# Layer 1's attention: one joint projection, and the mask applied behind the transposes by the vector engine

## The diff under test

The two projections become one: the weights stand side by side in 152 columns, two elements share a PSUM bank, and the bias is added with a 128-row operand whose first row alone counts. GpSimd's product is gone. TensorE transposes E itself; it also transposes the flags, which ScalarE copies out of PSUM; and VectorE multiplies the transposed exponentials by the transposed flags as it takes them out of PSUM (`masked`), in place of ScalarE's copies. In VectorE's list the masks of the third and fourth element stand ahead of the next tile's `waves`.

```diff
@@ -3474,9 +3474,11 @@
...
         st = Stage(nc, ctx, tag)
-        names = ["w_wave", "b_wave", "w_query", "b_query", "kw", "w_se1", "b_se1", "w_se2", "b_se2", "w_out"]
+        names = ["w_z", "b_z", "kw", "w_se1", "b_se1", "w_se2", "b_se2", "w_out"]
         w = {n: st.sb(n, list(dram[f"{tag}_{n}"].shape)) for n in names}
         tab = st.sb("tables", list(dram["wave_tables"].shape))
+        first_row = st.sb("first_row_s", [P, P])
+        WZ = W3 + P
         grid, absgrid, J = tab[:, 0:NS], tab[:, NS:2 * NS], tab[:, 2 * NS:2 * NS + P]
...
@@ -3495,28 +3497,34 @@
...
         E = [st.sb(f"E{j}", [P, H, P]) for j in range(2)]
-        A = [st.sb(f"A{j}", [P, H, P]) for j in range(2)]
         AT = [st.sb(f"AT{j}", [P, H, P]) for j in range(2)]
...
         bn, mv = st.sb("bn", [P, T, 6]), st.sb("mv", [P, T, 2])
-        misc, zw, zq, op, s1p = st.ps("misc", [P, NT]), st.ps("zw", [P, T, W3]), st.ps("zq", [P, T, P]), \
-            st.ps("op", [P, T, P]), st.ps("s1p", [P // 4, NT])
+        misc, zz, op = st.ps("misc", [P, NT]), st.ps("zz", [P, 2, BANK]), st.ps("op", [P, T, P])
+        s1p, ftp = misc[0:P // 4, :], st.ps("ftp", [P, T, P])
+        ft = [st.sb(f"ft{p}", [P, 2, P]) for p in range(2)]
         yp = st.ps("yp", [P, T, P])
...
             "loaded", "once", "consts", "xn_ready", "xt_done", "xt_ready", "z_done", "th_ready", "wave_ready", "wt_ready",
-            "e1_ready", "e1_exp", "dist_ready", "E_ready", "A_ready", "at_done", "at_ready", "pv_done",
+            "e1_ready", "e1_exp", "dist_ready", "E_ready", "ft_done", "ft_ready", "at_done", "at_ready", "pv_done",
             "o_ready", "ot_done", "ot_ready", "s1_done", "s1_ready", "s1_used", "s2_done", "s2_ready", "g_ready",
             "y_done", "yt_ready", "vec_step", "first_step", "last_step")}
-        n_loads = 16 * (len(names) + 1)
+        n_loads = 16 * (len(names) + 2)
         block = ctx.enter_context(nc.Block())
...
             return at * per + extra if i is None else i * (2 * per) + (at * per + extra)
+
+        joint = zz[:, :, 0:2 * WZ].rearrange("p b (t c) -> p b t c", t=2)
+        zw, zq = ([joint[:, b, :, lo:hi] for b in range(2)] for lo, hi in ((0, W3), (W3, WZ)))
+
+        def banked(a, b):
+            return a[:, 2 * b:2 * b + 2, :]
 
...
@@ -3534,6 +3542,7 @@
...
             sp.dma_start(tab[:, :], dram["wave_tables"]).then_inc(s["loaded"], 16)
+            sp.dma_start(first_row[:, :], dram["first_row"]).then_inc(s["loaded"], 16)
             sp.wait_ge(s["loaded"], n_loads)
...
@@ -3563,9 +3572,12 @@
...
 
-                dve.scalar_tensor_tensor(flat(wave), flat(th_w), 1.0, zw[:, :, :].rearrange("p a b -> p (a b)"),
-                                         ALU.add, ALU.mult).then_inc(s["wave_ready"], 1)
-                stt(flat(th_q), flat(th_q), 1.0, zq[:, :, :].rearrange("p a b -> p (a b)"), ALU.add, ALU.mult)
+                for b in range(2):
+                    last = dve.scalar_tensor_tensor(banked(wave, b), banked(th_w, b), 1.0, zw[b], ALU.add, ALU.mult)
+                last.then_inc(s["wave_ready"], 1)
+                for b in range(2):
+                    last = dve.scalar_tensor_tensor(banked(th_q, b), banked(th_q, b), 1.0, zq[b], ALU.add, ALU.mult)
+                link(last)
                 q = flat(th_q).rearrange("p (x d) -> p x d", d=PD)
...
@@ -3631,7 +3643,7 @@
...
                 stt(at[:, :, :], at[:, :, :], -1.0, at[:, :, :], ALU.mult, ALU.max)
-                need(dve, "A_ready", m, T, 2 * p + 2 - T)
+                need(dve, "ft_ready", m, 2, p - 1)
                 ts(hit[:, :, :], where[:, :, :], 0.0, None, ALU.is_ge)
...
@@ -3639,6 +3651,15 @@
...
 
+            def masked(m, t):
+
+                j = t % 2
+                dve.wait_ge(s["ft_ready"], count(m, 2, t // 2 + 1))
+                for a in range(2):
+                    dve.wait_ge(s["at_done"], count(m, 2 * T, 2 * t + a + 1))
+                    dve.tensor_tensor(AT[j][:, 4 * a:4 * a + 4, :], ptp[a][:, :, :], spread(ft[t // 2][:, j, :], 1, 4), ALU.mult)\
+                       .then_inc(s["at_ready"], 1)
+
             def attended(m):
...
@@ -3666,9 +3687,13 @@
...
                 spots(m, 1)
+                masked(m, 0)
                 if previous:
                     residual(before(m))
+                masked(m, 1)
                 sums(m)
+                masked(m, 2)
+                masked(m, 3)
                 if start_next:
...
@@ -3693,27 +3718,6 @@
...
 
-        @block.gpsimd
-        def _(pool):
-            pool.wait_ge(s["consts"], 1)
-
-            def matrix(m, t):
-                j = t % 2
-                pool.wait_ge(s["E_ready"], count(m, T, t + 1))
-                need(pool, "at_done", m, 2 * T, 2 * (t - 1))
-                pool.tensor_tensor(A[j][:, :, :], E[j][:, :, :], spread(flag[t // 2][:, j, :], 1, H), ALU.mult)\
-                    .then_inc(s["A_ready"], 1)
-
-            def tile(m):
-                for t in range(T):
-                    matrix(m, t)
-
-            tile((None, 0))
-            with pool.Fori(0, NI // 2 - 1) as i:
-                tile((i, 1))
-                tile((i, 2))
-            tile((None, NI - 1))
-
         @block.scalar
...
@@ -3731,8 +3735,10 @@
...
                     act.wait_ge(s["z_done"], count(m))
-                    act.activation(th_w[:, :, :], zw[:, :, :], ACT.Tanh, scale=0.5)
-                    act.activation(th_q[:, :, :], zq[:, :, :], ACT.Tanh, scale=0.5).then_inc(s["th_ready"], 1)
+                    for b in range(2):
+                        act.activation(banked(th_w, b), zw[b], ACT.Tanh, scale=0.5)
+                        last = act.activation(banked(th_q, b), zq[b], ACT.Tanh, scale=0.5)
+                    last.then_inc(s["th_ready"], 1)
 
...
@@ -3750,17 +3756,15 @@
...
                 act.wait_ge(s["dist_ready"], count(m, 2, t // 2 + 1))
-                need(act, "A_ready", m, T, t - 1)
+                need(act, "at_done", m, 2 * T, 2 * (t - 1))
                 for h in range(H):
...
 
-            def copies(m, t):
-                j = t % 2
-                for a in range(2):
-                    act.wait_ge(s["at_done"], count(m, 2 * T, 2 * t + a + 1))
-                    act.activation(AT[j][:, 4 * a:4 * a + 4, :], ptp[a][:, :, :], ACT.Copy).then_inc(s["at_ready"], 1)
+            def flags(m, p):
+                act.wait_ge(s["ft_done"], count(m, 2, p + 1))
+                act.activation(ft[p][:, :, :], ftp[:, 2 * p:2 * p + 2, :], ACT.Copy).then_inc(s["ft_ready"], 1)
 
...
@@ -3779,23 +3783,21 @@
...
                 exps(m, 0)
+                flags(m, 0)
                 if start_next:
...
                     finish(before(m), 2)
-                copies(m, 0)
                 if start_next:
...
                 exps(m, 2)
-                copies(m, 1)
+                flags(m, 1)
                 if start_next:
...
                     waves(after(m))
-                copies(m, 2)
-                copies(m, 3)
                 finish(m, 0)
...
@@ -3828,19 +3830,25 @@
...
                     for t in range(T):
-                        mm(zw[:, t, :], xT[:, t * P:(t + 1) * P], w["w_wave"][:, :], stop=False)
-                        mm(zw[:, t, :], core.ones[0:1, :], w["b_wave"][0:1, :], start=False)
-                        mm(zq[:, t, :], xT[:, t * P:(t + 1) * P], w["w_query"][:, :], stop=False)
-                        last = mm(zq[:, t, :], core.ones[0:1, :], w["b_query"][0:1, :], start=False)
+                        dst = joint[:, t // 2, t % 2, :]
+                        mm(dst, xT[:, t * P:(t + 1) * P], w["w_z"][:, :], stop=False)
+                        last = mm(dst, first_row[:, :], w["b_z"][:, :], start=False)
                     last.then_inc(s["z_done"], 1)
+
+            def turn_flags(m, p):
+                pe.wait_ge(s["dist_ready"], count(m, 2, p + 1))
+                need(pe, "ft_ready", m, 2, p)
+                for k in range(2):
+                    last = pe.transpose(ftp[:, 2 * p + k, :], flag[p][:, k, :], core.ident[:, :])
+                last.then_inc(s["ft_done"], 1)
 
...
                 j = t % 2
-                pe.wait_ge(s["A_ready"], count(m, T, t + 1))
+                pe.wait_ge(s["E_ready"], count(m, T, t + 1))
                 for a in range(2):
...
                     for h in range(4):
-                        last = pe.transpose(ptp[a][:, h, :], A[j][:, 4 * a + h, :], core.ident[:, :])
+                        last = pe.transpose(ptp[a][:, h, :], E[j][:, 4 * a + h, :], core.ident[:, :])
                     last.then_inc(s["at_done"], 1)
...
@@ -3867,12 +3875,14 @@
...
             def tile(m, previous=True, start_next=True):
+                turn_flags(m, 0)
                 if previous:
...
                 turn(m, 1)
+                turn_flags(m, 1)
                 weigh(m, 0)
...
@@ -4004,9 +4014,11 @@
...
          np.tile(np.float32([7.5 / 8, 2.0, 4.75 / 8, 8.5, 0.0, 5.25]), (P, 1))], axis=1).astype(np.float32)
```

(6 more changed lines are left out.)

## What the kernel has to compute

```python
wp = silu(x @ w_wave + b_wave).reshape(b, l, 3, H)          # b=64, l=128, H=8
freq = sigmoid(wp[:, :, 0]) * 15 + 1; phase = tanh(wp[:, :, 1]) * 16; decay = sigmoid(wp[:, :, 2]) * 9.5 + 0.5
freq_avg, phase_avg, decay_avg = freq.mean(-1), phase.mean(-1), decay.mean(-1)
q = silu(x @ w_query + b_query).reshape(b, l, H, POS)       # POS=16
sample_pos = centers + stride_grid * freq_avg + phase_avg   # 33 positions
valid = (sample_pos >= 0) & (sample_pos < l)
idx = clip(int(sample_pos), 0, l - 1)
values = x gathered at idx
rel = abs(stride_grid) * freq_avg
scores = where(valid, (q . key_weight) * rel * SCALE, -inf)
attn = softmax(scores) * exp(-rel / clip(decay_avg, 0.1)) * valid
attn = attn / (attn.sum(-1) + 1e-08)
out = einsum('blhsd,blhs->blhd', values, attn)
out = out * sigmoid(silu(out @ w_se1 + b_se1) @ w_se2 + b_se2)
out = silu(out @ w_out)
```

## Baseline

| | |
|---|---|
| time, median of 3 | 9187.45 us |
| the profiled execution's own time, its span | 9209.18 us, 9207.4 us |
| the stage's 64 products on GpSimd | start at 2426.4 to 3215.0 us |
| in 2420 to 3220 us: busy PE, DVE, ACT, POOL | 591.64, 530.34, 385.98, 151.39 us |
| granted TensorE clock in that stretch | 0.51 of full |

### Profiler output for the unedited kernel

How to read it: one execution, slowest core, us unless ns; L and a number is a source line. 1 busy time by engine, 2 the same in 40 slices (tenths; PEclk the granted TensorE clock), 3 DMA queues, 4 the chain that set the end, 5 groups by cost and what they waited for, 6 DMA issues and landing times. The chain is left out here.

```text
span 9207.4 us, 169655 instructions
## 1 busy us (share of the span) xinstructions
PE 6754.3 (73%) x52410; PEld 4727.3 (51%) x52473; DVE 5928.3 (64%) x15320; ACT 3958.7 (43%) x11055; POOL 2251.7 (24%) x2952
## 2 busy tenths in 40 slices
PE   6989998999777779672440003777789788879998
PEld 3656776666566657431310002566556477755555
DVE  6774554666566678668748885577368734346665
ACT  5774554333344534432150000677568644432322
POOL 5862221000011222100006662355056400000000
PEclk9998999999655589786665555777899978889999
DMA  1000000222000000000030001000000000012223
GB/s 34 0 5 14 13 13 29 93 88 90 23 0 0 0 16 8 8 0 0 12 112 0 0 0 37 4 0 0 5 3 0 16 0 0 0 58 89 86 87 90
DMA packets 202917, 237.84 MB, mean 26 GB/s; under 512 B 52858, under 2 KB 116800, under 8 KB 201792
## 3 DMA queue, kind: packets, MB, share of 16 engines
q1 hardware_dynamic: 202398, 232.65, 8.4%
q10 hardware_dynamic: 290, 2.59, 0.1%
HBM read 205.75 MB, written 25.17 MB: 25 GB/s over the span
## 5 line engine op out<-in xcount | busy, mean ns | idle before, releaser
L2073 ACT ACTIVATE L_ffn_act<-L_ffn_g 128x512 f32<-128x512 f32 x608 | 363.8, 598 | 1201.6 <-PE L_ffn_u L2139 1171.0
L2137 PE MATMUL L_ffn_g<-L_ffn_xT,L_ffn_w_g 128*128 128x512 f32 x1344 | 708.5, 609 | 78.1 <-DVE L_ffn_hid L1976 77.1
L2096 PEld LDWEIGHTS L_ffn_y<-L_ffn_w_d,L_ffn_hid 128*128 128x128 f32 x4864 | 631.3, 192 | 247.1 <-issue 246.1
L3436 PE MATMUL L_attn_out_y<-L_attn_out_w_o,L_attn_out_ot 128*128 128x128 f32 x128 | 50.9, 502 | 894.6 <-ACT L_attn_out_ot L3425 894.6
L1971 DVE TENSOR_TENSOR L_ffn_act<-L_ffn_act,L_ffn_u 128x512 f32<-128x512 f32 x576 | 395.9, 687 | 418.4 <-ACT L_ffn_act L2073 372.2
L2096 PE MATMUL L_ffn_y<-L_ffn_w_d,L_ffn_hid 128*128 128x128 f32 x4864 | 643.4, 275 | 0.0
L2139 PE MATMUL L_ffn_u<-L_ffn_xT,L_ffn_w_u 128*128 128x512 f32 x1216 | 622.3, 593 | 0.0
L3704 POOL TENSOR_TENSOR L_attn_A<-L_attn_E,L_attn_flag 128x1024 f32<-128x1024 f32 x64 | 151.4, 2366 | 1540.5 <-ACT L_attn_E L3755 1525.2
L3436 PEld LDWEIGHTS L_attn_out_y<-L_attn_out_w_o,L_attn_out_ot 128*128 128x128 f32 x128 | 32.0, 310 | 910.5 <-ACT L_attn_out_ot L3425 896.3
L1976 DVE TENSOR_TENSOR L_ffn_hid<-L_ffn_act,L_ffn_wb 128x512 f32<-128x512 f32 x576 | 398.5, 692 | 34.2 <-DVE L_ffn_act L1971 3.6
L2994 ACT ACTIVATE L_xattn_E<-L_xattn_ring,L_xattn_top 128x128 f32<-128x128 f32 x1024 | 362.2, 379 | 90.4 <-DVE L_xattn_top L2892 90.4
(11 more groups left out here) (659 smaller groups left out, 18819.1 us busy)
## 6 DMA issues: line engine op xcount, KB each, us to landing
L_ffn_wb<-L_ffn_scratch SPq DMA_DIRECT2D x1024, 128.0 KB, 2.9
L_ffn_wb<-L_ffn_scratch SPq DMA_DIRECT2D x256, 64.0 KB, 2.0
L_xattn_kraw<-in_ctx_slots SPq DMA_DIRECT2D x64, 77.0 KB, 2.4
L_xattn_vmain<-in_ctx SPq DMA_DIRECT2D x128, 32.0 KB
L_xattn_vrest<-in_ctx SPq DMA_DIRECT2D x256, 6.5 KB
L_xattn_rzd<-L_xattn_rz SPq DMA_DIRECT2D x64, 64.0 KB, 1.9
L_attn_scratch_q<-L_attn_in_conv_q SPq DMA_DIRECT2D x16, 256.0 KB, 2.4
L_attn_scratch_k<-L_attn_in_conv_k SPq DMA_DIRECT2D x16, 256.0 KB, 2.8
```

The costliest lines, as they stand in the source:

```text
L2073: act.activation(act_t[j][:, :], gp[j][:, :], ACT.Silu).then_inc(s["act_ready"], 1)
L2096: last = pe.matmul(yp[:, t, :], hid[j][:, t * P:(t + 1) * P], w["w_d"][:, k, :], start=(k == 0 and t == 0), stop=(gated and k == NCHK - 1) ...
L2137: last = pe.matmul(gp[j][:, :], w["w_g"][:, k, :], xT[p][:, :], start=True, stop=True)
```

## Timing with the edit

Faster: a run takes 1.2% less time than it did.

The kernel after takes 9078.12 us (median of 4 runs, 9059.74 to 9085.77) against 9187.44 us before: a ratio of 0.9876 with a 95% interval of 0.9857 to 0.9895, so it is faster by about 1.2%, or 109.3 us.

What follows compares the result with a forecast made beforehand. The prediction took no engine to be full, a chain through all of them setting a tile. Per tile 3.8 + 1.1 - 2.7 = 2.2 us gained, 33 us in fifteen, gave 9155 us, range 9095 to 9200.

Steps and rivals of the forecast that it cites:

- The step that failed: Projections: a 152-column matmul estimated at 0.8 us, eight joint ones 6.4 us against 10.2 us, 3.8 us less per tile.
- GpSimd's way out of the chain: Between exponential and transpose: GpSimd's 2.35 us leave, first two transposes start about 1.1 us earlier, net of flag transposes.
- The cost of VectorE's order: After the projections: VectorE masks the fourth element before the next waves, weighted sum 2.7 us later, VectorE ends the chain.
- The stalls behind GpSimd: VectorE's stretch from next waves through samples: 12.0 us before, loses stalls behind GpSimd, estimated at 9.9 us.
- about 51 us: Whole stage: time of one tile before the change, from sixteen tiles between GpSimd's first and last product, 788.6 us.

## Review

### Why the prediction was right in direction and wrong in size

The prediction was 9155 us, within 9095 to 9200; 9078 came, below the range. It foresaw 33 us from the stage's fifteen tile distances (from the first to the last `attended`, which comes once per tile) and got 100.8. The main cause of the gain is the projections: with the joint projections alone, GpSimd still masking, the kernel took 9107.4 us (9195.8 before, in that comparison), and the stage became 79.8 us shorter.

**The step that failed: "I estimate 0.8 us for 152 columns, so eight joint ones take 6.4 us: 3.8 us less per tile".** The joint matmuls came every 0.51 us and took about 4.1 us, 6.1 us less per tile. Over fourteen tiles that is 85.2 us where the estimate makes 53.2. It missed a cost that the change removes on the side: the bias operand had one row, between operands of 128, and now has 128. With that operand alone exchanged and all matmuls kept, the kernel took 9142.0 us (9195.8 before), and an element's four matmuls 1.71 us in place of 2.55. With the joint projections and a one-row bias the matmuls came every 0.80 us and took 6.4 us, so the estimate fits a kernel that keeps the old operand. Its stated base, 1.91 us for 512 columns, would give 0.57 us for 152 in proportion; why it was set at 0.8 it doesn't say, so the exact agreement with the one-row kernel may be luck. The diff shows the exchange (a one-row vector of ones against a 128-row operand), and the prediction has no term for it.

**GpSimd's way out of the chain, first transposes 1.1 us earlier per tile:** the right mechanism, sized too small. From a tile's first sampling step to the projections (the front of a tile) it is 18.5 us in place of 20.3 where the clock is at half, so 1.8 us.

**The cost of VectorE's order, 2.7 us per tile, VectorE ending the chain:** right in kind, sized too large. VectorE now has to mask the fourth element before it turns to the next tile's waves, and `attended` follows VectorE's own work with no wait. From the projections' end to `attended` is the tail of a tile. With the one-row bias put back, the waves began 7.6 us after the projections, their stretch took 9.6 to 9.9 us, and `attended` came at 17.3 to 17.6 us, against 8, 9.9 and 17.9 foretold: about 2.1 us later than the 15.2 before in most tiles. In the kernel as changed it came at 16.5 us in most tiles, since TensorE ran the transposes and part of the weighing behind the projections at full clock.

**The stalls behind GpSimd, in VectorE's stretch of 12.0 us:** right, though they are not all of what that stretch lost. In the kernel before, a small VectorE operation (128x12) that runs during GpSimd's product ends only just behind it:

```profile
2711.90 2.34 POOL L3704 TENSOR_TENSOR L_attn_A<-L_attn_E,L_attn_flag 128x1024 f32<-128x1024 f32 x1 [14.38 <-ACT L_attn_E L3755]
2712.49 1.99 DVE L3551 TENSOR_TENSOR L_attn_fpd<-L_attn_fpd,L_attn_tables 128x12 f32<-128x12 f32 x2
```

In that trace the 15 of these operations that overlap a product took 1.70 to 1.78 us each, the 17 others 0.17 us; the mean of 974 ns mixes the two, and without GpSimd it is 171 ns. That is 1.6 us per tile. Another 1.0 us of the old stretch was a wait for ScalarE, which is gone too. The Trainium skill, page "SBUF — State Buffer", section "SBUF: two separate sides", says that VectorE and GpSimd share one pair of ports and that, when a VectorE instruction with two SBUF inputs meets a GpSimd instruction that reads SBUF, whichever starts first holds the pair for its whole instruction and the other is blocked; the trace agrees, with 1.78 us against 0.17.

**What the prediction didn't have: the clock.** The prediction's prices are all read at half clock, and it has no term for a rise. From first to last `attended` it was at full for 82 us, against 14 before. In one tile the second element's weighing took 1.86 us instead of 3.43, but the fourth's transposes then waited 1.50 us for ScalarE, so only part of a rise is gained. Tile distances were 45 to 45.9 us in the early tiles with one rise, behind the projections, and 44.3 to 44.5 us with a second one ahead of them, so the second gives at most 1.6 us. By the tiles with and without a rise, an estimate of what the clock added is 17 us of the 100.8: 11.5 behind the projections (14 tiles at -2.1 us would lose 29.4, and 17.9 were lost) and 5.3 ahead of them (14 tiles at 1.8 us would gain 25.2, and 30.5 were gained).

For one early tile the terms add up: 6.1 (projections) + 1.7 (front) - 1.6 (tail) = 6.2 us, against a measured 52.2 - 45.9 = 6.3. Of the 68 us between 33 and 100.8, the projections are 32, the tail 20 (37.8 foretold as lost, 17.9 measured) and the front 15 (15.4 foretold, 30.5 measured); the last distance makes up the rest. The masks alone, with the old projections, left the kernel within its noise (9196.3 us against 9195.8). The prediction's "about 51 us" for a tile was low as well (788.6 us in sixteen are 49.3, and most full tiles took 52.2), but nothing in its sum rests on that.

### What to carry to other kernels

Look at the rows of each operand in a chain of small matmuls, not only at columns and counts: an operand of one row between ones of 128 cost 0.2 to 0.3 us at every change (at 1.2 GHz), a zero-padded one of 128 rows takes that away, and an order with half the changes takes half of it away. A price read from the old kernel may be used for a new one only if what sets it stays. Taking work off GpSimd and onto VectorE paid nothing by itself, since VectorE's order lost 1.9 us per tile where the earlier transposes gained 1.8, and paid 20.9 us with the joint projections, so try the parts of such a change apart and together.

### What the runs showed of the hardware

A change of the operands' rows from 128 to one or back delays the next float32 matmul by about 0.21 us (elements of 1.71, 2.13 and 2.55 us with none, two and four changes), and by 0.30 us with 152 columns (pairs of 1.60 us against 1.01). The weight loads themselves hardly differ; these are the groups of the kernel with the joint projections and the one-row bias (busy us, mean ns | idle before, and what ended it):

```profile
L3822 PEld LDWEIGHTS L_attn_zz<-L_attn_w_z,L_attn_xT 128*128 128x128 f32 x120 | 30.8, 316 | 13.7 <-issue 13.7
L3822 PEld LDWEIGHTS L_attn_zz<-L_attn_b_z,ones 1*128 1x128 f32 x120 | 29.8, 308 | 18.3 <-issue 18.3
```

A load of one row takes 308 ns, one of 128 rows 316 ns, but both stand behind idle time that ends with "issue", a wait that the profile can't name. The Trainium skill, page "TensorE: Matmul & The Clock Gate", section "LDWEIGHTS (loading the stationary operand)", says that a load's time goes by its columns and not by the rows of the contraction. For the load by itself the trace agrees, 308 against 316 ns. For the spacing of the matmuls a change of rows does count, 0.80 us a matmul against 0.51.

The starts show what the change takes away. In the kernel with the one-row bias the load starts together with its own matmul (2479.66), after 0.30 us of idle time; in the kernel after, the load of the same bias starts 0.25 us ahead of its matmul (2444.64), while the matmul before it is still running:

```profile
2479.66 0.50 PEld L3822 LDWEIGHTS L_attn_zz<-L_attn_b_z,ones 1*128 1x128 f32 x2 [0.30 <-issue]
2444.39 0.59 PEld L3822 LDWEIGHTS L_attn_zz<-L_attn_b_z,L_attn_first_row_s 128*128 128x128 f32 x2
```

So without a change the load runs beside the matmul ahead of it, and behind a change it starts only about as that matmul ends (2479.72 by its modelled end). What in the engine holds it back is not shown.

The clock rose far less where the one-row operand stayed: from first to last `attended` it was at full for 10 to 24 us in the four kernels that have it, and for 48 to 82 us in the three that don't. That goes with the row change; what in it holds the clock down was not tested.
